# Weighting matmuls of a causal attention issued in triples instead of pairs

## The chip, the cores and the metric

One core of a Trainium2 chip runs the whole kernel. The metric is the device time of one execution in microseconds (us), lower is better. TensorE is called PE below, its weight loads PEld, VectorE DVE, ScalarE ACT, GpSimd POOL and SyncE SP.

## The reference, cut to what matters

```python
mod = (silu(c) @ wmod).reshape(2, 6, 1, 128)
sa, ca, ga, sb, cb, gb = ...
h = layernorm(x) * (1 + ca) + sa          # x: 2 x 1024 x 128
Q, K, V = (h @ W_dq) @ W_uq, (h @ W_dkv) @ W_uk, (h @ W_dkv) @ W_uv   # 16 heads of 8
scores = einsum('bqhd,bkhd->bhqk', Q, K) / sqrt(8)
attn = softmax(where(causal, scores, -inf))
x = x + ga * (einsum('bhqk,bkhd->bqhd', attn, V) @ W_o)
h = layernorm(x) * (1 + cb) + sb
x = x + gb * moe(h)                       # a shared expert and the best 2 of 8 experts
```

The inner width is 128, a hidden layer of an expert has 512 units, all inputs are fp32. The change concerns the attention alone.

## The kernel before, in words

**Tasks.** Attention is cut into eight tasks (`T`): one batch and four heads (`HQ`) each. A task runs over two query chunks `c` of 512 columns (`HALF`), and a chunk over key blocks `j` of 128 keys, four of them in chunk 0 and eight in chunk 1, since the mask is causal. Q and K stand as three bf16 parts each, stacked on 72 partitions, so one bf16 matmul gives scores of fp32 quality.

**Maxima ahead of scores.** Scores are computed twice. First with queries on the partitions: a *max unit* (`max_scores`, L1242) puts up to 512 columns into one of three PSUM buffers `mx` (`RING`), and DVE reduces them to a row maximum (`max_unit`, L916), with L930 a plain reduce of 512 columns, with L926 a masked reduce of a diagonal block, in pieces of 512, 384, 256 or 128 columns. The negated maxima go over POOL (`split_max`) and a transpose on PE (`turn_max`, L1266, copied by DVE at L947) into three further rows of the Q operand. Then with keys on the partitions: a *score unit* (`score_unit`, L1269) gives scores less their maximum in one of three PSUM buffers `sc`, a diagonal one with an added mask matmul (L1291), and ACT takes the exponential into `pr` (`exps`, L681). A task has 38 max units (`NM`) and 38 score units (`NU`). Units 0 to 10 belong to chunk 0, 11 to 37 to chunk 1.

**Weighting.** The four heads of one key block in one chunk are a *group*, twelve in a task (`NG`). `weigh` (L1295) multiplies their exponentials by the values (with a column of ones, which gives the sum) in fp32: each head fills 32 of the 128 columns of the array, and all accumulate in the PSUM bank `oacc[:, c]`. A group has 512, 384, 256 or 128 query columns, by the causal cut: 512, 384, 256, 128 in chunk 0, and 512 five times, 384, 256, 128 in chunk 1. `pr` holds five groups (`NBUF`), so the exponentials of a group wait for the weighting of the fifth before it. After the last group of a chunk ACT copies `oacc` out (`o_out`, L694), PE transposes the copy into an `mx` buffer (`turn_out`, L1310) and DVE divides by the sum (`attn_out`, L949).

**The order.** `attention_order` (L85) writes one list by hand, and PE, ACT, DVE and POOL each walk through their part of it. For each score unit `g` it appends the score unit, then one max unit, which by then is a task and two units ahead (score unit k of a task is followed by max unit k + 2 of the next task), then the groups whose last score unit is at least `LAG` = 3 units back, then an `out` if one is due. "Position k" below is what is appended for score unit k of a task. The lines that the steps of the prediction use are these:

```python
if a >= RING:                                    # L1246, max_scores
    pe.wait_ge(s["aux_free"], a - RING + 1)      # DVE has reduced the unit three before
...
if g >= RING:                                    # L1274, score_unit
    pe.wait_ge(s["exp_done"], g - RING + 1)
...
pe.wait_ge(s["exp_done"], NU * t + LAST_SCORE[k] + 1)   # L1300, weigh
```

Maxima, transposed maxima, transposed outputs (and a few matmuls of the projection in the first tasks) all take the `mx` buffers in turn. In the first task groups are weighed one at a time, from the second on two at a time: after positions 10, 13, 21, 29 and 37, and after position 2 of the next task. The last task's remaining four come at its end. A run of weighting matmuls between other matmuls is called a *burst*.

Of the kernel before, what the change touches and what calls it, by code (L numbers as in the profile page):

```python
# [67 lines left out]
NG = len(GROUPS)  # L68
# [16 lines left out]
def attention_order(tasks):  # L85

    order = []
    maxes = [(t, k) for t in range(tasks) for k in range(NM)]  # L90
    turns = []
    outs = []
    group = 0

    def turn_due():
        for x in turns:
            x[0] -= 1
        while turns and turns[0][0] <= 0:
            order.append(("turn", *turns.pop(0)[1]))

    def next_max():
        turn_due()
        if maxes:
            t, k = maxes.pop(0)
            order.append(("max", t, k))
            if (t, k) in BETWEEN:
                order.append(BETWEEN[t, k])
            if k in LAST_MAX:
                turns.append([SPLIT, (t, LAST_MAX.index(k))])

    for _ in range(AHEAD):
        next_max()
    for g in range(tasks * NU):
        order.append(("score", g // NU, g % NU))
        for _ in range(3 if g < CATCH_UP else 1):
            next_max()
        while group < tasks * NG:
            pair = 1 if group < NG else 2
            if NU * (group // NG) + LAST_SCORE[group % NG + pair - 1] > g - LAG:
                break  # L120
            for k in range(group % NG, group % NG + pair):
                order.append(("weigh", group // NG, k))
                if k in LAST_GROUP:
                    outs.append((g + OUT, (group // NG, LAST_GROUP.index(k))))
            group += pair
        while outs and outs[0][0] <= g:
            order.append(("out", *outs.pop(0)[1]))
    while group < tasks * NG:
        order.append(("weigh", group // NG, group % NG))
        if group % NG in LAST_GROUP:  # L130
            outs.append((0, (group // NG, LAST_GROUP.index(group % NG))))
        group += 1
    order += [("out", *x) for _, x in outs]
    return order


def adaln_layer(nc, x, cT, wmod, wdqT, wdkvT, wuq, wuk, wuv, wo, wr1, br1, wr2, br2,
# [7 lines left out]
    NQ = 16 // HQ  # L145
    T = B * NQ
    ORDER = attention_order(T)
    AUX = [x for x in ORDER if x[0] not in ("score", "weigh", "xturn")]
    PLACE = {x: a for a, x in enumerate(AUX)}
# [1415 lines left out]
```

## Time and profile before

| | us |
|---|---|
| median of 3 runs | 481.34 |
| the three runs | 476.48, 482.3, 481.34 |
| the profiled execution (one of the three) | 476.48 |
| its span, first to last instruction | 474.7 |
| PE busy in the span | 413.5 |
| DVE busy in the span | 326.9 |
| ACT busy in the span | 267.2 |

The span is divided into the input stage (to about 57 us), attention (57 to 298 us), and the expert layer. Busy times are shares of the whole span; the same engine can be the limit in one stretch and wait in the next.

### The profile page before, as it was taken

How to read it: one execution, taken by the hardware profiler on the slowest of the kernel's cores; microseconds unless marked ns; L12 is line 12 of the kernel's file. 1: busy time of each engine (PE TensorE's matmuls, PEld its weight loads, DVE VectorE, ACT ScalarE, POOL GpSimd, SP SyncE). 2: the span in 40 equal slices, each digit the busy share in tenths (PEclk: the TensorE clock that was granted, in tenths of full speed). 3: DMA queues.
4: the chain of work that ended last, by engine and by line, in shares of the span. 5: the costliest groups of instructions: out<-in, count | busy, mean ns of one | idle time of the engine just before them, and what ended most of it. 6: DMA issues, size and time to landing. Idle time of an engine off the chain costs nothing. (4 is left out here: it accounts for less than half of the span.)

```text
span 474.7 us, 8852 instructions
## 1 busy us (share of the span) xinstructions
PE 413.5 (87%) x2914; PEld 239.5 (50%) x2914; DVE 326.9 (69%) x1137; ACT 267.2 (56%) x607; POOL 119.6 (25%) x191
## 2 busy tenths in 40 slices
PE   4678999989999999999999989657898999999910
PEld 3242333543534435344353432524487999999910
DVE  5688897898988889888898700398965445544607
ACT  3352167556766667666676787326605755764622
POOL 2160033200100101001010001000027777777720
PEclk9976599999999999999999999979799999999965
DMA  5334030034110301103000083002001111112243
GB/s 142 99 105 141 37 86 18 2 99 137 50 55 1 86 19 48 56 1 87 18 2 3 0 270 88 0 0 90 0 12 52 52 49 53 51 51 48 54 165 123
DMA packets 20874, 29.08 MB, mean 61 GB/s; under 512 B 3828, under 2 KB 15333, under 8 KB 20197
## 3 DMA queue, kind: packets, MB, share of 16 engines
q1 hardware_dynamic: 17901, 23.01, 16.1%
q0 software_dynamic: 2496, 5.12, 3.9%
q8 instruction: 23, 0.38, 0.3%
q10 hardware_dynamic: 432, 0.39, 0.3%
q14 instruction: 22, 0.18, 0.1%
HBM read 20.44 MB, written 7.80 MB: 59 GB/s over the span
## 5 line engine op out<-in xcount | busy, mean ns | idle before, releaser
L691 ACT ACTIVATE pr<-sc 128x512 f32<-128x512 f32 (+1 forms) x304 | 156.4, 581 | 92.9 <-PE sc L1291 55.7
L1257 PE MATMUL mx<-S 72*128 72x512 bf16 (+3 forms) x384 | 116.6, 349 | 7.5 <-DMA S<-q_parts 3.8
L926 DVE CUSTOM_DVE_ANT_0 masked<-mx,later 128x128 f32<-128x128 f32 (+3 forms) x256 | 110.5, 485 | 10.8 <-PE mx L1257 10.4
L1286 PE MATMUL sc<-S 75*128 75x512 bf16 (+3 forms) x384 | 112.5, 332 | 1.4 <-ACT pr L691 0.9
L930 DVE TENSOR_REDUCE mxp<-mx 128x1 f32<-128x512 f32 x128 | 81.9, 684 | 23.6 <-PE mx L1257 23.5
L1306 PE MATMUL oacc<-pr,vb 128*32 128x512 f32 (+3 forms) x768 | 73.5, 496 | 0.0
L770 ACT ACTIVATE pr<-sc,bcur 128x128 f32<-128x128 f32 x156 | 44.5, 370 | 39.9 <-PE sc L1503 39.9
L1257 PEld LDWEIGHTS mx<-S 72*128 72x128 bf16 x384 | 35.4, 100 | 50.6 <-DVE mxp L926 15.9
L1286 PEld LDWEIGHTS sc<-S 75*128 75x128 bf16 x384 | 35.4, 98 | 50.1 <-issue 25.0
L587 POOL DMA_INDIRECT pr<-hidden_rows,inv x39 | 39.9, 1024 | 66.4 <-DVE inv L1101 54.8
L545 POOL CAST neg<-negm 128x16 bf16<-128x16 f32 x16 | 3.1, 196 | 183.4 <-DVE negm L939 183.4
L1291 PE MATMUL sc<-after,identb 128*128 128x128 bf16 (+2 forms) x176 | 43.6, 248 | 0.0
L1503 PE MATMUL sc<-S,vb 128*128 128x128 f32 x312 | 41.6, 276 | 1.9 <-DVE S L1111 1.6
L594 POOL DMA_INDIRECT token_results<-S,goal x39 | 40.2, 1030 | 11.9 <-issue 7.9
L1516 PE MATMUL oacc<-vb,pr 128*128 128x128 f32 x312 | 41.4, 276 | 0.6 <-ACT pr L770 0.6
L1516 PEld LDWEIGHTS oacc<-vb,pr 128*128 128x128 f32 x312 | 38.6, 192 | 4.8 <-issue 3.8
L1503 PEld LDWEIGHTS sc<-S,vb 128*128 128x128 f32 x312 | 37.9, 192 | 2.5 <-DVE S L1111 1.8
L1306 PEld LDWEIGHTS oacc<-pr,vb 128*32 128x32 f32 x768 | 19.6, 109 | 33.3 <-issue 16.2
L1122 DVE COPY vb<-S 128x512 f32 x39 | 18.0, 461 | 19.2 <-issue 18.3
L1111 DVE COPY S<-mx 128x128 f32<-128x128 f32 x39 | 11.2, 290 | 26.6 <-PE mx L1494 26.3
L1291 PEld LDWEIGHTS sc<-after,identb 128*128 128x128 bf16 x176 | 17.5, 100 | 7.8 <-issue 1.6
L954 DVE RECIPROCAL rden<-mx 128x16 f32<-128x16 f32 x16 | 4.1, 253 | 24.7 <-PE mx L1315 24.6
(233 smaller groups left out, 450.4 us busy)
## 6 DMA issues: line engine op xcount, KB each, us to landing
S<-q_parts SPq DMA_DIRECT2D x48, 96.0 KB
S<-k_parts SPq DMA_DIRECT2D x21, 192.0 KB
S<-in_we SPq DMA_DIRECT2D x1, 2048.0 KB, 9.3
S<-in_we SPq DMA_DIRECT2D x4, 512.0 KB, 9.9
parts<-token_results SPq DMA_DIRECT2D x4, 512.0 KB, 5.3
x_sb<-in_x SPq DMA_DIRECT2D x4, 256.0 KB, 3.9
hidden_rows<-parts SPq DMA_DIRECT2D x1, 1024.0 KB, 4.2
out_y<-attn SPq DMA_DIRECT2D x4, 256.0 KB, 2.3
```

The source lines that it names most:

```text
L587: pool.indirect_dma_start(xrow[:, i % FREE, :], None, hd, bass.IndirectOffsetOnAxis(ap=inv[:, i:i + 1], axis=0)).then_inc(rows_in[i % FREE ...
L594: pool.indirect_dma_start(yd, bass.IndirectOffsetOnAxis(ap=goal[:, i:i + 1], axis=0), yst[:, i % ROWS, :], None).then_inc(y_stored[i % ROW ...
L691: act.activation(pr[:, group % NBUF, h:h + n, at:at + w], src, ACT.Exp, scale=float(DK) ** -0.5).then_inc(s["exp_done"], 1)
L770: ins = act.activation(hid[:, i % 2, P * f:P * f + P], sc[:, i % 2, P * f:P * f + P], ACT.Silu, bias=bcur[:, i % FREE, f:f + 1])
L926: ins = dve.tensor_tensor_reduce(masked[:, d % 2, w * m:w * m + w], mx[:, a % RING, w * m:w * m + w], later[:, HALF - w:HALF], 1.0, LOWEST ...
L930: ins = dve.tensor_reduce(mxp[:, c, place, h:h + n, i - 4 * c], mx[:, a % RING, 0:n * w].rearrange("p (h n) -> p h n", h=n), AX_X, ALU.max)
L1257: ins = pe.matmul(dst[:, w * m:w * m + w], S3[0:CROSS, r3, 1, q:q + P], S3[0:CROSS, r3, 0, kk:kk + w], start=(m == 0), stop=True, skip_gro ...
L1286: ins = pe.matmul(dst[:, w * m:w * m + w], S3[0:CROSS + 3, r3, 0, kk:kk + P], S3[0:CROSS + 3, r3, 1, q:q + w], start=(m == 0), stop=True, ...
L1291: ins = pe.matmul(dst[:, 0:n * w].rearrange("p (h n) -> p h n", h=n)[:, :, 0:P], identb[:, :], after[:, 0:n, :], start=False, stop=True, s ...
L1306: ins = pe.matmul(oacc[VW * h:VW * h + VW, c, at:HALF], vb[:, t % 2, j, h, :], pr[:, group % NBUF, h, at:HALF], start=(j == 0), stop=(j == ...
L1503: ins = pe.matmul(sc[:, i % 2, P * f:P * f + P], wcur[:, i % 2, P * f:P * f + P], xTg[:, i % 2, :], start=True, stop=True)
L1516: ins = pe.matmul(oacc[:, i % 2, 0:P], hid[:, i % 2, P * f:P * f + P], wcur[:, i % 2, FF + C * f:FF + C * f + C], start=(f == 0), stop=(f ...
```

## The change

From the second task on, three groups are weighed back to back in place of two. With twelve groups in a task this gives four bursts in place of six: after position 12 (groups 0, 1, 2), 21 (3, 4, 5), 33 (6, 7, 8) and after position 2 of the next task (9, 10, 11). The `out` of chunk 0 follows group 3, so it moves from position 16 to position 24. The `out` of chunk 1 stays after position 5 of the next task. The first task is as before.

```diff
         while group < tasks * NG:
-            pair = 1 if group < NG else 2
+            pair = 1 if group < NG else 3
             if NU * (group // NG) + LAST_SCORE[group % NG + pair - 1] > g - LAG:
                 break
```

## Rows read from the trace of the kernel before

**Rows 1.** The page: span, then busy time of each engine.

```profile
span 474.7 us, 8852 instructions
PE 413.5 (87%) x2914; PEld 239.5 (50%) x2914; DVE 326.9 (69%) x1137; ACT 267.2 (56%) x607; POOL 119.6 (25%) x191
```

**Rows 2.** Busy time by stretch: a middle task, the last; clock, DMA.

```profile
140.03:169.69 29.66, 29.32 (x226) 13.06 (x225) 25.00 (x89) 20.26 (x41) 2.05 (x9) 1.00 0.15 42
258.65:284.53 25.88, 24.23 (x191) 10.15 (x190) 11.14 (x32) 19.05 (x40) 0.83 (x4) 1.00 0.39 121
```

**Rows 3.** Who waited for whom, whole span: total, times, longest.

```profile
PEld mx L1257 <- DVE mxp L926: 15.9, 47, 1.0
PEld mx L1257 <- DVE mxp L930: 11.0, 37, 0.8
```

**Rows 4.** PE in order of time (start, length): single burst, then a pair.

```profile
71.53 1.07 PE L1306 MATMUL oacc<-pr,vb 128*32 128x512 f32 x8
72.53 0.39 PE L1286 MATMUL sc<-S 75*128 75x512 bf16 x1
...
145.34 0.38 PE L1257 MATMUL mx<-S 72*128 72x512 bf16 x1
145.64 1.92 PE L1306 MATMUL oacc<-pr,vb 128*32 128x512 f32 x16
147.50 0.39 PE L1286 MATMUL sc<-S 75*128 75x512 bf16 x1
```

**Rows 5.** DVE in order of time, 143 to 169 us: spacing of reduces.

```profile
144.69 0.55 DVE L926 CUSTOM_DVE_ANT_0 masked<-mx,later 128x384 f32<-128x384 f32 x1
...
164.90 0.28 DVE L926 CUSTOM_DVE_ANT_0 masked<-mx,later 128x128 f32<-128x128 f32 x1
...
165.11 0.28 DVE L926 CUSTOM_DVE_ANT_0 masked<-mx,later 128x128 f32<-128x128 f32 x1
...
165.65 1.89 DVE L930 TENSOR_REDUCE mxp<-mx 128x1 f32<-128x512 f32 x3 [0.26 <-PE mx L1257]
167.46 0.25 DVE L954 RECIPROCAL rden<-mx 128x16 f32<-128x16 f32 x1
...
167.95 0.68 DVE L930 TENSOR_REDUCE mxp<-mx 128x1 f32<-128x512 f32 x1
...
168.88 0.42 DVE L926 CUSTOM_DVE_ANT_0 masked<-mx,later 128x256 f32<-128x256 f32 x1
...
169.23 0.42 DVE L926 CUSTOM_DVE_ANT_0 masked<-mx,later 128x256 f32<-128x256 f32 x1
```

**Rows 6.** PE in order of time, the stretch after position 13.

```profile
165.01 0.39 PE L1286 MATMUL sc<-S 75*128 75x512 bf16 x1
165.23 0.38 PE L1257 MATMUL mx<-S 72*128 72x512 bf16 x1
...
166.57 0.66 PE L1315 MATMUL mx<-ident,osb 128*128 128x128 f32 x4
...
169.37 0.39 PE L1257 MATMUL mx<-S 72*128 72x512 bf16 x1
```

**Rows 7.** DVE in order of time, the stretch after position 2.

```profile
156.65 0.56 DVE L926 CUSTOM_DVE_ANT_0 masked<-mx,later 128x384 f32<-128x384 f32 x1 [0.69 <-PE mx L1257]
...
158.32 0.26 DVE L954 RECIPROCAL rden<-mx 128x16 f32<-128x16 f32 x1
...
159.10 0.69 DVE L926 CUSTOM_DVE_ANT_0 masked<-mx,later 128x512 f32<-128x512 f32 x1 [0.20 <-DVE attn L956]
...
161.16 1.28 DVE L930 TENSOR_REDUCE mxp<-mx 128x1 f32<-128x512 f32 x2
```

**Rows 8.** PE in order of time, the same stretch.

```profile
156.00 0.39 PE L1286 MATMUL sc<-S 75*128 75x512 bf16 x1
...
160.54 0.38 PE L1257 MATMUL mx<-S 72*128 72x512 bf16 x1
```

**Rows 9.** PE in order of time, output transposes of chunk 0 in the last task.

```profile
282.16 0.66 PE L1315 MATMUL mx<-ident,osb 128*128 128x128 f32 x4 [0.60 <-ACT osb L699]
```

## The prediction

> **What bounds the kernel now.** I read the page first: PE is busy for 87% of the span, DVE for 69%, ACT for 56% [rows 1]. By that PE is the limit, and whatever shortens its list shortens the kernel. The next view, busy time by stretch, is taken over one task from burst to burst: 29.66 us, in which PE is busy for 29.32, DVE for 25.00 and ACT for 20.26, at full granted clock and with 15% of the DMA engines' time [rows 2]. A busy PE row here includes matmuls that start late, since the modelled ends overlap, so I went on to the list of waits. There PE's next max unit waits for DVE to free an `mx` buffer, 47 times after a masked reduce and 37 times after a plain one, each short [rows 3]. So PE and DVE are both near the limit, and DVE's 4.66 idle microseconds a task are the question. The view in order of time shows where they are: behind the bursts. During a burst PE makes no max unit, DVE works off at most the three that are queued, and then waits.
>
> **What the change removes.** A single group of 512 columns takes 72.53 - 71.53 = 1.00 us to the next score matmul, a pair of them 147.50 - 145.64 = 1.86 [rows 4]. The second group thus costs 0.86, and 0.14 is paid once a burst, at its exit. At the entry the burst starts 0.30 after the last max matmul [rows 4], where ordinary neighbours of 512 columns stand 0.22 apart [rows 6]: 0.09 more. A burst costs 0.23 us beside its work. The second to the seventh task go from six bursts to four, the last from five to four (its last four groups were joined already): 13 bursts fewer, 13 x 0.23 = 3.0 us of PE's time.
>
> Instructions, shapes and DMAs stay the same in number. The `out` of chunk 0 moves by eight positions, with its ACT copy, its four transposes and its DVE division; all keep their distance to the group before. The copy of `oacc` is due before group 0 of the next task at position 12, a long way off. POOL's copy of values waits for the last group of two tasks back, which stays at position 2. SP counts freed buffers by their place in the list, and the transposed maxima keep their places in PE's list. I cost these at nothing: what hides them is the rest of a task, and if that cover were gone the price would be the wait of the outputs, below. Of the five `pr` buffers the nearest new case is score unit 15, which needs group 0, weighed after position 12 in place of 10. It still comes first on PE, so ACT does not stop there.
>
> **What it adds: a longer famine for DVE, and a longer feast after it.** The rule is L1246: a max unit waits until the one three buffers earlier is reduced. DVE's spacing from start to start: three plain reduces take 167.46 - 165.65 = 1.81, so 0.60 each; a masked piece of 256 columns 0.35, of 128 columns 0.21, and both lie some 0.07 closer than they last, so 0.48 for 384 columns (0.55 long) [rows 5] and 0.61 for 512 (0.69 long) [rows 7]. A unit of two 256 pieces takes 0.69, one of four 128 pieces 0.85. An output takes 0.49 before a plain reduce [rows 5], 159.10 - 158.32 = 0.78 before a masked one [rows 7]. The maxima of a chunk take 2.06 - 3 x 0.61 = 0.23, between 159.10 and 161.16 [rows 7]. PE makes a score and a max unit in 0.44, two spacings of 0.22 [rows 6]. DVE is therefore slower by some 0.2 a position, and the three buffers absorb that for only a few positions.
>
> I test the rule on a stretch that is there. After position 13 PE starts at 165.01, DVE gets its first unit 0.64 later at 165.65, then come three reduces, an output, a reduce and two pieces of 256: 1.81 + 0.49 + 0.60 + 0.69 = 3.59 (the two halves run to 169.23 by their spacing) [rows 5]. The max matmul three buffers on, the last before the burst, starts at 169.37 [rows 6], 0.13 after DVE should be through. So a stretch lasts 0.65 + the DVE work up to the fourth last buffer + 0.13, and then 0.22 for the last max matmul and 0.09 of entry, wherever this is more than PE's own work.
>
> The four new stretches:
> Positions 3 to 12 begin as before at 156.00 [rows 8], and DVE comes to max unit 11 at 161.16 [rows 7]. In the kernel before, PE went into a burst after max unit 12, started at 160.54 [rows 8]. Now it goes on to max unit 14, which needs unit 11 reduced: 161.16 + 0.60 + 0.13 = 161.89. The stretch is 5.89 + 0.31 = 6.20. PE alone would start that unit at 160.54 + 4 x 0.22 = 161.42, about 0.5 earlier.
> Positions 13 to 21: the turn of the maxima first (DVE's first max unit at 0.95, estimated from 0.65 and the 0.3 of a transpose and its entry), then 0.85 + 4 x 0.60 + 0.69. Max unit 23 starts at 0.95 + 3.94 + 0.13 = 5.02, the stretch is 5.33.
> Positions 22 to 33: 0.65 + 2 x 0.60 + 0.48 + 0.78 for the output + 3 x 0.48 + 3 x 0.60 + 0.13 = 6.48, with the last steps 6.79.
> Positions 34 to 2: 0.65 + 2 x 0.61 + 0.23 + 0.85 + 2 x 0.69 + 0.13 = 4.46. Max unit 4 has 384 columns, so 0.25 follows: 4.71. PE's own way to that unit, by 0.22 for 512 columns, is 3.7 (seven scores with their masks 2.14, six max units 1.26, a transpose 0.3), about 0.75 less.
> Sum 23.03. The bursts weigh 7.74 (six times 0.86 and, by their columns, twice 0.65 + 0.43 + 0.215) and exit four times for 0.14: 8.30. A task takes 31.33 in place of 29.65, 1.68 more, with the 0.46 of two spared bursts already in it.
>
> Six tasks, the second to the seventh, have max units beside their scores: 6 x 1.68 = 10.1 us. In the last task DVE has next to nothing to do [rows 2] and PE follows ACT. There one burst less stands against longer pauses of ACT: from -0.2 (its fee) to +0.6 (the 0.60 that its output waits now [rows 9], once more). I take 0. The profiled execution would go from 476.48 to 486.6. It is the fastest of the three shown and stands 4.9 under their median; the median, 481.34, would go to 491.4.
>
> **Unknown terms.** Max units beside outputs and turns are where the sum is softest. If the output costs DVE 0.49 in place of 0.78, and the first unit after the turn comes at 0.65, a task loses 1.1 and the six lose 6.5. If the last task's wait for outputs, 0.60, comes to PE in each task, it is 2.3 a task, 14 in all. I keep 1.68: the masked unit after an output has its own row, and the order of turn and max unit on PE is fixed.
>
> **The rivals.**
> *PE alone decides.* The ring of three holds, DVE has 4.66 us of room a task, and the 13 fees are the whole effect: 481.3 - 3.0 = 478.3, which is not slower. For it: the page's 87% against 69% [rows 1]. Against it: the 84 waits of PE for DVE, that already stand after bursts of two [rows 3]. The Trainium skill, TensorEngine Tiling (Array Packing), section Key Properties, has a rule on this side: a change of the array's tiling mode drains TensorE, so fewer changes mean fewer drains. The entry and exit of a burst agree with it, and by that rule alone the time would be this 478.3. Chance 0.08.
> *Two of the four stretches stay PE's.* If the first and the last stretch keep PE's own length (0.5 and 0.75 less), a task loses 0.43 and the kernel 2.6 us; if only one does, 7.1 or 5.6. That gives 484 to 488.5. For it: PE's own length there is only one to two units short of DVE's. Chance 0.27.
> *The output of chunk 0 stops PE.* `out` waits for ACT's copy, queued behind the exponentials that first arrive after the burst; PE stands at L1312 with all scores and max units behind it. It comes 1.56 us after the burst now [rows 6]. In the last task it waits longer [rows 9]. At 0.6 more a task this adds 3.6 to the sum: 495. It decides from 0.4 us a task on, where the time leaves the forecast's band. Against it: the distance in positions is the same as before. Chance 0.10.
>
> **How the numbers follow.** Forecast, 488.5 to 494 with 491.4 as its centre: 0.55. About 2% (9.6 us) is what a measurement of this kernel can tell from no change, and the centre (10.1) is just over it. Some three fifths of the forecast's chance are over 2%, the rest under it: slower by over 2%, 0.33 + 0.10 = 0.43; within 2%, 0.22 + 0.27 + 0.07 = 0.56; faster by over 2%, 0.01, as no term gives 9.6 us back. The range runs from 482, below the second rival but for executions like the profiled one, to 496, which takes in the third; it leaves out the first rival and little else.
>
> **What would show it.** Right: tasks of some 31.3 us from burst to burst; 28 bursts from the second task on, the triples 2.08, 2.08, 2.72 and 1.43 long to the next score; waits of PE's max units on DVE (L926, L930) up by a microsecond or more a task and no longer only after the two last positions; DVE idle near 6.3 us a task with the same work; the clock unchanged. Wrong: tasks of 29.2 us, with PE's max matmuls 0.44 apart right to the next burst; or PE's waits at L1315 or for ACT at L1286 grown in place of those on DVE; or bursts whose fee differs from 0.23.

## The result, and the profile after

The changed kernel is slower: 488.13 us median of 12 runs (487.24 to 490.37) against 477.33 for the kernel before, also 12 runs (474.65 to 482.3). The ratio is 1.0216, 95% interval 1.0181 to 1.0251: clear of no change, while whether it is over 2% is not settled. Ratios and their intervals leave out executions over 1.5% above the fastest of their kernel. The forecast was 491.4 against 481.34, a ratio of 1.021. The profiled execution took 488.13 with a span of 486.4, 11.7 more than the span of before.

On the page after, PE has 7.2 us more busy time, ACT 0.9, and DVE's is nearly the same as in [rows 1]:

```profile
span 486.4 us, 8852 instructions
PE 420.7 (86%) x2914; PEld 240.3 (49%) x2914; DVE 326.4 (67%) x1137; ACT 268.1 (55%) x607; POOL 119.8 (25%) x191
```

Instructions are the same in number and size, so PE's extra busy time is the first thing to explain. Busy time by stretch, from the end of one task's last burst to the next (start:end, length, busy PE, PEld, DVE, ACT, POOL, then granted clock and DMA):

```profile
94.67:130.45 35.78, 32.87 (x236) 14.52 (x232) 28.12 (x96) 20.59 (x40) 2.05 (x9) 0.95 0.26 79
...
130.45:161.25 30.80, 29.83 (x229) 13.34 (x225) 24.81 (x88) 20.37 (x40) 2.05 (x9) 1.00 0.14 40
...
283.46:310.20 26.74, 23.23 (x172) 8.30 (x168) 1.10 (x4) 18.50 (x38) 1.80 (x1) 0.94 0.54 159
```

The same three stretches of the kernel before:

```profile
94.28:126.35 32.07, 30.50 (x237) 14.05 (x233) 28.24 (x96) 20.26 (x40) 2.05 (x9) 1.00 0.30 88
273.40:298.02 24.62, 21.40 (x172) 7.97 (x169) 1.10 (x4) 18.81 (x39) 1.80 (x1) 1.00 0.58 173
```

The middle task stands in [rows 2] with 29.66. A middle task grew by 1.14 with DVE's work unchanged: DVE is now idle for 30.80 - 24.81 = 5.99 us of it, 4.66 before. The second task grew by 3.7 and the last by 2.1, and there the clock is under 1.00. Of PE's extra busy time 2.4 us lie in the second task, 1.8 in the last, and 0.5 in each task between. The list of waits, to be held against [rows 3] (26.9 us before):

```profile
PEld mx L1257 <- DVE mxp L930: 21.9, 55, 0.8
PEld mx L1257 <- DVE mxp L926: 19.9, 42, 1.0
...
PEld mx L1315 <- ACT osb L699: 9.8, 15, 1.2
```

PE's waits for a free `mx` buffer are 41.8 us, up from 26.9. The wait of the output transposes for ACT is 9.8, against 9.5 in the same list of before. PE in order of time over one middle task, each burst with the last max matmul ahead of it and the score matmul behind it, shows the four new stretches:

```profile
130.45 0.39 PE L1286 MATMUL sc<-S 75*128 75x512 bf16 x1
...
136.06 0.39 PE L1257 MATMUL mx<-S 72*128 72x512 bf16 x1
136.38 2.14 PE L1306 MATMUL oacc<-pr,vb 128*32 128x512 f32 x24
138.45 0.39 PE L1286 MATMUL sc<-S 75*128 75x512 bf16 x1
...
143.77 2.14 PE L1306 MATMUL oacc<-pr,vb 128*32 128x128 f32 x24
145.84 0.39 PE L1286 MATMUL sc<-S 75*128 75x512 bf16 x1
...
152.35 2.78 PE L1306 MATMUL oacc<-pr,vb 128*32 128x512 f32 x24
155.06 0.34 PE L1286 MATMUL sc<-S 75*128 75x384 bf16 x1
...
159.81 1.50 PE L1306 MATMUL oacc<-pr,vb 128*32 128x384 f32 x24
161.25 0.39 PE L1286 MATMUL sc<-S 75*128 75x512 bf16 x1
```

The bursts take 2.07, 2.07, 2.71 and 1.44 to the next score, the stretches between them 5.93, 5.32, 6.51 and 4.75 (forecast 6.20, 5.33, 6.79 and 4.71). Two are right and two are 0.28 short, each the one that holds an output. DVE in the third stretch:

```profile
146.49 1.29 DVE L930 TENSOR_REDUCE mxp<-mx 128x1 f32<-128x512 f32 x2 [1.21 <-PE mx L1257]
147.69 0.55 DVE L926 CUSTOM_DVE_ANT_0 masked<-mx,later 128x384 f32<-128x384 f32 x1
...
148.16 0.25 DVE L954 RECIPROCAL rden<-mx 128x16 f32<-128x16 f32 x1
...
148.66 0.55 DVE L926 CUSTOM_DVE_ANT_0 masked<-mx,later 128x384 f32<-128x384 f32 x1
...
150.09 2.48 DVE L930 TENSOR_REDUCE mxp<-mx 128x1 f32<-128x512 f32 x4
```

DVE's first unit comes 0.65 after the burst (145.84 to 146.49), as forecast, and from then on DVE runs without a pause. The output takes 148.66 - 148.16 = 0.50 before a masked unit, not 0.78. The 0.78 in [rows 7] held a wait of 0.20, and that wait stands in the fourth task alone, before the change and after it. In the kernel before, the other five of these six tasks already show 0.50. Here are the lines of its third task, and then those of the fourth task of the changed kernel, with the wait:

```profile
128.66 0.26 DVE L954 RECIPROCAL rden<-mx 128x16 f32<-128x16 f32 x1
...
129.16 0.68 DVE L926 CUSTOM_DVE_ANT_0 masked<-mx,later 128x512 f32<-128x512 f32 x1
```

```profile
163.56 0.26 DVE L954 RECIPROCAL rden<-mx 128x16 f32<-128x16 f32 x1
...
164.34 0.69 DVE L926 CUSTOM_DVE_ANT_0 masked<-mx,later 128x512 f32<-128x512 f32 x1 [0.20 <-DVE attn L956]
```

What DVE waits for there is not shown. In the kernel before it cost nothing (the fourth task took 29.65 like the third); in the changed kernel, where DVE is the limit, it makes the fourth task 31.08 long in place of 30.80.

The rest of the loss is clock. In the second task, the stretch before its first triple and the triple itself:

```profile
98.50:103.89 5.39, 3.42 (x22) 1.59 (x21) 5.05 (x13) 2.78 (x5) 0.69 (x4) 1.00 0.29 88
103.89:107.66 3.77, 3.77 (x26) 1.01 (x25) 1.42 (x3) 0.10 (x1) 0.14 (x1) 0.55 0.19 78
```

The triple took 3.77 in place of 2.07, at a granted clock of 0.55, so mostly at the lower of the two levels, 1.2 GHz, after PE had been busy for only 3.42 of 5.39 us. It waited there for DVE, which worked on the gates (L904 to L913, a calculation done once, in this task) from 98.95 to 102.00: 1.23 us at one max unit, then 0.53 and 0.21 at the next two. A second triple, in the last task at 302.19, took 4.28 in place of 2.71. These two are 1.70 + 1.57 = 3.3 us.

So the 11.7 us between the two spans are: 4 x 1.14 and, in the fourth task, 1.42 from the third to the seventh (6.0), 3.7 in the second (1.7 of it clock), 2.1 in the last (1.6 of it clock), and -0.15 before and after attention.

### The profile page after: what moved, and what is told of

Its sections match the earlier page's. It is cut to its first block and busy times, and to the rows that moved or that the text cites. A ratio compares the mean times of both kernels' runs of the same rounds, so it can differ in the third digit from the quotient of the medians.

```text
span 486.4 us, 8852 instructions
## 1 busy us (share of the span) xinstructions
PE 420.7 (86%) x2914; PEld 240.3 (49%) x2914; DVE 326.4 (67%) x1137; ACT 268.1 (55%) x607; POOL 119.8 (25%) x191
## 5 line engine op out<-in xcount | busy, mean ns | idle before, releaser
L926 DVE CUSTOM_DVE_ANT_0 masked<-mx,later 128x128 f32<-128x128 f32 (+3 forms) x256 | 111.1, 486 | 24.7 <-PE mx L1257 23.5
L930 DVE TENSOR_REDUCE mxp<-mx 128x1 f32<-128x512 f32 x128 | 80.3, 683 | 11.3 <-PE mx L1257 11.3
L1306 PEld LDWEIGHTS oacc<-pr,vb 128*32 128x32 f32 x768 | 21.2, 112 | 36.2 <-issue 24.5
L926 DVE DVE_READ_ACCUMULATOR2_ANT mxp<- 128x1 f32 x256 | 21.3, 83 | 0.0
```

Source lines behind the costliest of these rows:

```text
L926: ins = dve.tensor_tensor_reduce(masked[:, d % 2, w * m:w * m + w], mx[:, a % RING, w * m:w * m + w], later[:, HALF - w:HALF], 1.0, LOWEST ...
L930: ins = dve.tensor_reduce(mxp[:, c, place, h:h + n, i - 4 * c], mx[:, a % RING, 0:n * w].rearrange("p (h n) -> p h n", h=n), AX_X, ALU.max)
L1306: ins = pe.matmul(oacc[VW * h:VW * h + VW, c, at:HALF], vb[:, t % 2, j, h, :], pr[:, group % NBUF, h, at:HALF], start=(j == 0), stop=(j == ...
```

## The experiments

**The theory.** A max unit may not start before DVE has reduced the one three buffers earlier. Behind a longer burst DVE first starves and then limits PE. **Rivals:** ACT or the moved output is what PE waits for; the loss comes from the positions chosen and not from the length of the bursts; the half clock belongs to triples as such.

### Taking DVE's work away

Half of each reduce is left out, in both kernels, so DVE finds maxima of half the keys and the results are not those of the attention:

```diff
-    masked[:, d % 2, w * m:w * m + w], mx[:, a % RING, w * m:w * m + w], later[:, HALF - w:HALF],
+    masked[:, d % 2, w * m:w * m + w // 2], mx[:, a % RING, w * m:w * m + w // 2], later[:, HALF - w:HALF - w // 2],
...
-    mx[:, a % RING, 0:n * w]
+    mx[:, a % RING, 0:w // 2]
...
-    scale=float(DK) ** -0.5
+    scale=0.002
```

> The kernel before with half of DVE's work on the maxima: each reduce reads the first half of the columns, so the maxima are of half the keys, and the exponential's scale is 0.002 in place of 0.354 so that it stays finite; PE's, ACT's and all other work are the same in number and size. Theory (PE's waits for an mx buffer come from DVE): these waits go, a task falls from 29.65 to about 29.1 us, 3 to 4 us less in all. It is the base for the next run.

> The changed kernel with the same half of DVE's work on the maxima left out (maxima of half the keys, scale 0.002). Theory (the loss is DVE's famine and feast, and without it the spared burst fees remain): it is now faster than the pairs with the same cut, by 0.46 us a task (28.6 against 29.1) and 1 to 3 us in all, so the sign turns. Rival (the loss comes from ACT, from the moved output or from the bursts themselves): triples stay some 6 to 10 us slower than pairs with the same cut.

Medians of four runs each: 472.59 with pairs, 471.47 with triples. One middle task of each, pairs first:

```profile
123.46:152.45 28.99, 28.72 (x228) 13.17 (x225) 17.71 (x88) 20.20 (x40) 2.05 (x9) 1.00 0.15 43
```

```profile
128.79:157.26 28.47, 28.15 (x229) 13.76 (x225) 17.48 (x88) 19.97 (x40) 2.05 (x9) 1.00 0.15 43
```

The sign turns: a task of triples is 0.52 shorter, where two spared bursts at 0.23 make 0.46. Across the middle tasks the four periods are 28.98 to 28.99 with pairs and 28.47 to 28.48 with triples. ACT's work, the positions and the moved output are the same as in the changed kernel, so none of them makes the loss without DVE's work. The medians of the whole differ by 1.1 us, inside the scatter of either kernel (470.03 to 473.32 and 469.50 to 474.82), so the sign is shown by the tasks and not by the whole. The triples' profile again holds two bursts at half clock in attention (3.77 at 104.35 and 4.25 at 289.19), the pairs' one. The pairs themselves came out at 28.99 for 29.1, but 8.1 us under the 480.69 of the uncut kernel in the median, where 3 to 4 were expected.

### One more buffer for DVE

The six PSUM buffers are dealt four to the maxima and two to the scores:

```diff
-    sc = ctx.enter_context(nc.psum_tensor("sc", [P, RING, 512], F32))
-    mx = ctx.enter_context(nc.psum_tensor("mx", [P, RING, 512], F32))
+    ps = ctx.enter_context(nc.psum_tensor("ps", [P, 6, 512], F32))
+    sc, mx = ps[:, 0:3, :], ps[:, 2:6, :]
...
-    RING = 3
+    RING = 4
+    SRING = 2
```

The score units and their exponentials take `SRING` in place of `RING`.

> The kernel before with the six PSUM buffers dealt otherwise: four for the maxima (mx) and two for the scores (sc), in place of three and three. Theory: the score units now wait for ACT's exponential of two units before, so the pairs lose 1.0 to 1.3 us a task (near 30.8), although DVE's waits shrink. It is the base for the next run.

> The changed kernel with four mx buffers and two sc buffers. Theory (the ring of three is what turns a longer burst into a loss): with a fourth unit queued for DVE the triples are no longer slower than the pairs with the same buffers, a task near 30.3 against 30.8, 2 to 4 us faster in all. Rival (DVE has too much work whatever it may queue, or another cause): triples stay slower than pairs with the same buffers by 1 us a task or more.

Medians 493.79 (488.27 to 497.88) with pairs and 492.45 (488.69 to 493.59) with triples, against 480.69 for the kernel before. One middle task, pairs first:

```profile
128.63:160.10 31.47, 30.98 (x228) 12.12 (x224) 25.31 (x90) 21.22 (x40) 2.07 (x9) 1.00 0.13 39
```

```profile
125.22:156.22 31.00, 30.59 (x228) 12.23 (x225) 25.00 (x88) 21.04 (x40) 2.05 (x9) 1.00 0.13 40
```

Both lose by the two score buffers, more than expected (31.47 and 31.00 for 30.8 and 30.3), but their difference is the one expected: triples are 0.47 a task ahead. The 2 to 4 us expected for the whole did not show: without the pairs' 497.88 (the profiled one) the medians are 492.31 and 492.45. The change of buffers also moved the limit. What PE's score units wait for ACT, pairs first:

```profile
PEld ps L1289 <- ACT pr L692: 65.1, 165, 1.0
```

```profile
PEld ps L1289 <- ACT pr L692: 69.5, 189, 1.2
```

In the kernel before this wait was 12.3 us, 27 times. PE's waits for DVE are down to 6.3 and 7.7 us behind masked reduces, and to 2.2 behind plain ones in either. So with four buffers a longer burst hardly costs PE waits for DVE, as the theory has it. But PE is now held back by ACT, which gives DVE time of its own, and the two runs do not separate this from the fourth buffer. That the depth of the ring decides the sign agrees with them and is not shown by them alone.

### Four at a time

```diff
-    pair = 1 if group < NG else 3
+    pair = 1 if group < NG else 4
```

> Four groups at a time, three bursts a task. Theory (a max unit waits for the one three buffers earlier; DVE works off at most three units in a burst and then waits): a task gets longer again by some 0.7 us against triples although one more burst fee of 0.23 is spared, so about 32 us from burst to burst in place of 30.8, and 492 to 495 in all. Rival (it is the number of triples' positions or their stretches that happen to be bad, not the length of a burst): the same as triples or up to 2 us faster by the seven spared fees.

Four executions took 497.07, 507.41, 508.65 and 508.9 us. The 497.07 is 2 us over the upper end of the expectation, the other three 12 to 14. The rows are of the longest: one middle task, then the stretch before one of its bursts, and that burst.

```profile
134.53:167.94 33.41, 31.42 (x227) 13.25 (x225) 24.62 (x88) 20.56 (x40) 2.05 (x9) 0.95 0.16 47
160.00:163.95 3.95, 2.93 (x23) 1.58 (x23) 3.92 (x22) 2.92 (x6) 0.83 (x4) 1.00 0.00 0
163.95:167.94 3.99, 3.99 (x34) 1.33 (x33) 0.75 (x5) 0.00 (x0) 0.00 (x0) 0.57 0.41 104
```

The burst of 512, 384, 256 and 128 columns asks for 2.15 + 0.14 = 2.29 and took 3.99, 1.70 more at half clock. Without that the task is 31.7, near the 32 expected. The rival, that triples' positions are bad and not the length of a burst, would have given no more than the triples' 488. What I did not expect is that the clock now falls in middle tasks too, in every one of this execution. Ahead of the burst PE was busy for 2.93 of 3.95 us while DVE was busy nearly throughout. A longer burst costs by DVE's famine, and in this execution by the clock as well. Whether the clock fell in the middle tasks of the execution of 497.07 is not known, as that one has no profile.

### Where the clock is lost

Triples in the second task alone, in the last alone, and in those between alone:

```diff
-    pair = 1 if group < NG else 3
+    pair = 1 if group < NG else 3 if group // NG == 1 else 2
...
+    pair = 1 if group < NG else 3 if group // NG == 7 else 2
...
+    pair = 1 if group < NG else 3 if 2 <= group // NG <= 6 else 2
```

> Triples in the second task alone (the first that the change touches), pairs from the third on. In the trace of the changed kernel the stretch from the end of this task's predecessor to its last burst is 3.1 us longer than before, 1.7 of it in one burst that took 3.77 us in place of 2.08 at a granted clock of half. Theory (DVE's famine behind the longer burst, plus a clock that falls while PE waits for DVE ahead of that burst, where the gates take DVE's time): about 3 us slower than the kernel before, with that burst at half clock again. Rival (the fall of the clock came by chance): about 1.2 us slower, the burst 2.08 long.

> Triples in the eighth task alone, pairs before it. The changed kernel lost 2.8 us there, 1.6 of it in a burst of 4.28 us at half clock. Theory (longer waits of PE for ACT ahead of the burst let the clock fall): about 2.8 us slower than before. Rival (chance, or what the tasks before had shifted): 0 to 1.2 us slower, all bursts at full clock.

> Triples in the third to the seventh task, pairs in the second and the eighth. Theory (each steady task loses 1.14 us to DVE's famine, and the clock is lost at the two ends alone): 5.5 to 6.5 us slower than before, no burst at half clock in these tasks. Rival (the clock is lost wherever triples stand): 8 us or more. Rival (PE alone decides): 2.3 us faster, ten bursts less at 0.23.

In the second task alone: ratio 1.0132 (1.0031 to 1.0234). In the last alone: 1.0118 (0.9989 to 1.0247), which is not clear of no change. In the middle alone: 1.0115 (1.0011 to 1.0219). The medians are 483.52, 482.23 and 483.59 against 476.99, so 6.5, 5.2 and 6.6 us more, where about 3, about 2.8 and 5.5 to 6.5 were expected. Together that is more than the whole change costs, and with intervals this wide the times alone don't decide between the theories. The profiles say more. The second task with triples alone, its first triple, and the next task, in pairs:

```profile
94.49:130.12 35.63, 32.44 (x234) 14.43 (x233) 28.11 (x96) 20.57 (x40) 2.05 (x9) 0.95 0.26 79
130.12:159.77 29.65, 29.20 (x226) 13.08 (x224) 24.89 (x88) 20.25 (x40) 2.05 (x9) 1.00 0.14 41
...
103.92:107.32 3.40, 3.40 (x25) 0.92 (x24) 1.20 (x3) 0.00 (x0) 0.00 (x0) 0.60 0.19 78
```

The second task lost 3.6 us, 1.3 of it again in the first triple at reduced clock, and the tasks behind it are untouched. With triples in the last task alone, two triples ran slow (3.45 for 2.07 and 4.41 for 2.72) and the task took 28.41 in place of 24.62, 3.8 more (2.1 in the changed kernel, by the rows above). With triples in the middle alone, a middle task takes 30.79 at full clock as in the changed kernel, and the third to the seventh take 5.96 more than before, with no burst at half clock. That is the theory's 5.5 to 6.5 and not its rival's 8. But its last task, in pairs, lost clock as well:

```profile
125.84:156.63 30.79, 29.71 (x227) 13.32 (x225) 24.84 (x90) 20.37 (x40) 2.05 (x9) 1.00 0.13 40
...
289.97:293.34 3.37, 3.37 (x17) 0.59 (x16) 0.00 (x0) 1.10 (x3) 0.00 (x0) 0.54 1.04 260
296.97:300.51 3.54, 3.54 (x18) 0.60 (x17) 0.00 (x0) 1.04 (x3) 0.00 (x0) 0.52 0.00 0
```

Two pairs took 3.37 and 3.54 in place of 1.86. So in the last task, where PE follows ACT, the half clock is no property of triples. To see whether the kernel before has it too, and whether the gates bring it in the second task:

```diff
-    (2, 3): ("mod", 0, 0), (2, 9): ("gates", 0, 0)}
+    (2, 3): ("mod", 0, 0), (2, 27): ("gates", 0, 0)}
```

> The kernel before, unchanged, to see with a profile what its times of 475 to 478 and of 480 to 484 us come from. Theory (bursts of the last task at half clock in some executions, as the pairs of two experiments had them there): a profiled execution over 480 us has one to three bursts of the last task 1.4 to 1.7 us longer than their columns ask for, one under 478 us has none, and the steady tasks take 29.65 us in both. Rival: the steady tasks or the expert layer are longer.

> The changed kernel with the gate matmuls (and the 2.4 us that they take on DVE) moved in the second task from behind max unit 9 to behind max unit 27, so that they no longer stand ahead of the first triple. Theory (that triple ran at half clock because PE had stood still in long waits for DVE just before it): the first triple takes 2.08 us in place of 3.77, and the second task falls from 35.8 to about 34.1 us, unless the third burst, which now follows the gates, takes the loss over. Rival (the clock falls at the first triple for another reason): it stays at 3.4 to 3.8 us.

> The kernel before with the same move of the gates. It had no burst at half clock in the second task, so the theory gives no change: the task within 0.5 us of 32.07, the whole within 1 us. Rival (the place of the gates costs DVE time whatever the bursts are): 1 us or more slower or faster in this task.

The kernel before, once more: 480.83 median of ten runs, ratio 0.9998. The profile fell on an execution of 478.15, between those under 478 and those over 480, so the expectation for either was not put to the test as stated. Its middle tasks take 29.65, and its last task has one pair at half clock:

```profile
273.55:299.79 26.24, 22.72 (x171) 8.17 (x169) 1.10 (x4) 18.81 (x39) 1.80 (x1) 0.93 0.55 162
...
284.90:288.15 3.25, 3.25 (x18) 0.60 (x17) 0.00 (x0) 0.88 (x2) 0.00 (x0) 0.56 1.12 284
```

That is 1.62 over the 24.62 of the first profile, nearly the whole distance from 476.48 to 478.15; the part behind attention took 176.7 and 176.6. The first profile of the same kernel has the same stretch and the same pair at full clock:

```profile
281.20:284.53 3.33, 2.44 (x11) 0.94 (x11) 0.55 (x2) 3.33 (x8) 0.00 (x0) 1.00 1.13 313
284.53:286.39 1.86, 1.86 (x18) 0.42 (x17) 0.00 (x0) 1.09 (x3) 0.00 (x0) 1.00 1.14 286
```

The same matmuls with the same two waits ahead of them (0.60 for `osb`, 0.19 for `pr`) kept the clock in one execution and lost it in another. PE's waits alone therefore do not decide it. The executions of 480 to 482 in this kernel show a mean granted clock of 0.91 to 0.92, those under 478 of 0.92 to 0.94. That they lost two or three bursts in this way would fit, but none was profiled, so it is not shown.

With the gates moved, triples: 489.61 median, ratio 1.0183 (1.0103 to 1.0264). The profiled execution is the longest of the five, 497.0 us: it came to the second task 7.1 us later than that of the changed kernel (101.76 for 94.67). The other four took 488.98 to 490.3. The first triple had its full clock (2.08), and the burst behind the gates lost it in its place (the stretch before, the burst, a middle task):

```profile
123.00:127.83 4.83, 3.90 (x17) 1.47 (x17) 4.80 (x12) 2.40 (x5) 0.00 (x0) 0.79 0.00 0
127.83:132.91 5.08, 5.08 (x26) 0.99 (x25) 0.81 (x4) 0.17 (x1) 0.00 (x0) 0.53 0.00 0
139.09:169.89 30.80, 29.71 (x227) 13.34 (x225) 24.81 (x88) 20.36 (x40) 2.05 (x9) 1.00 0.13 40
```

Three groups of 512 took 5.08 in place of 2.72, and the second task 37.33. Pairs with the gates moved: 486.33 median, ratio 1.0139 (1.0031 to 1.0246). A pair at 117.65 took 3.19 in place of 1.86, and the second task 34.75 in place of 32.07. I had expected no change there. Half of the 2.7 us is the clock in that pair; the other half is not, so the rival, that the place of the gates costs time whatever the bursts are, holds as well. In the last task of this execution two more pairs ran at half clock (3.51 and 3.50).

So in the second task the fall moves with the gates, in pairs and triples. With the gates at their old place and three `mx` buffers, the first triple lost its clock in all three traces that have one there, and the pair kept it in all five. In the kernel before, that pair comes right behind PE's wait of 1.23 for the gates; in the changed kernel two more waits (0.53 and 0.21) come before the triple. Which of these differences decides is not shown. The Trainium skill (TensorE: Matmul & The Clock Gate, section A second HAM failure mode: psum-queue depth-cycling) describes a clock that swings because PE pauses between groups as it cycles through PSUM. The rows of half clock above agree with it in that each stands behind a stretch in which PE waited for DVE or ACT; but a middle task of the changed kernel has such waits too (2.8 and 1.8 us behind L930 and L926) and kept 1.00.

## Why the prediction was right, and where it was not

**The burst fee** of 0.23 held: the triples lasted 2.07, 2.07, 2.71 and 1.44, within 0.01 of the forecast, and with half of DVE's work on the maxima left out two bursts less gave 0.52 a task. The first rival is true as a mechanism, with 28.47 against 28.99 in that pair of runs; it doesn't decide here. That a change of tiling mode drains TensorE, as the Trainium skill has it (TensorEngine Tiling (Array Packing), Key Properties), agrees with these 0.52, but no run separates it from the change between bf16 and fp32 that comes with every burst.

**The ring of three** was the right step: its first landing (0.65) and its spacings held, the stretches without an output came out at 5.32 and 4.75 for 5.33 and 4.71, and with half of DVE's work left out the sign turned. The rivals of two stretches left to PE and of an output that stops PE did not come about: all four are DVE's, and PE's wait at L1315 did not grow (9.8 for 9.5).

**The output before a masked unit** was mis-sized, as 0.78 from a single row that held a wait of 0.20, in the one task that has it. It measured 0.50, and it stands in two stretches: the sum of a task was 31.33, the task took 30.80, 1.14 of loss in place of 1.68. The prediction named this case among its unknown terms, with 1.1 a task, but reached that figure by one shorter output (0.29) and an earlier first unit after the turn (0.30); what came were two shorter outputs, with the turn as forecast. Without the slow triple the second to the seventh task lost 8.0 us in place of 10.1: 6.0 in the third to the seventh, and 2.0 in the second, where the gates lie.

**The last task** was taken at 0 between -0.2 and +0.6. Without its slow burst it lost 2.1 - 1.6 = 0.5, inside these bounds. **The clock** was forecast unchanged, and that step failed: two triples at half clock cost 3.3 us in the profiled execution. The prediction looked at the clock of a middle task and of a stretch into the last [rows 2], both at 1.00 in that one execution, and not at what longer waits of PE might do at the gates and in the last task.

So the profiled execution came out 11.7 longer for the 10.1 forecast because errors of opposite signs met: 2.1 too much in the six tasks, against 3.3 of clock and 0.5 in the last task that were not in the sum. That the two totals are so near is luck. The medians differ by 10.8, and 488.13 lies 3.3 under the 491.4 mainly since the median of before fell from 481.34 (3 runs) to 477.33 (12 runs). What is left open is how much clock the 12 runs lost on average against the kernel before, which loses it in some executions too.

## What to carry to other kernels

Before making a run of matmuls longer to spare switches, count what the engine fed by the other matmuls can work off during the run: buffers times its time per unit. Here that is three units of some 0.6 us, or 1.8. As the first new unit comes 0.65 after the burst, a burst beyond some 1.2 us idles DVE (an estimate from these spacings; pairs of 1.86 did so already), and DVE's lost time can come back as waits of PE in the stretch behind, 26.9 us with pairs and 41.8 with triples. An engine with 19% of idle time in a task (5.99 of 30.80) can be the limit in every stretch of it. And a duration taken from one row should be checked for a wait inside it, and against the same row of another task.

## What the runs showed of the hardware that was not expected

Bursts in which PE was busy throughout ran at 0.52 to 0.62 of the clock, each behind a stretch that held PE's waits: 3.77 for 2.07, 3.99 for 2.29, 5.08 for 2.72. In the second task, moving the wait moved the slow burst. But not every such wait has this effect: the same stretch of the last task of the kernel before was followed by a pair of 1.86 at full clock in one execution and of 3.25 at 0.56 in another. Its last task was 24.62 us long in the first profile and 26.24 in the second, and its times ran from 474.65 to 482.3; how much of that range is this effect is not shown.
